# Pairwise field products on one core: all matmuls in 64-row, 32-column tiles, sums and y on one row half beside terms on the other

### What is the reference?

```python
rows, cols = np.triu_indices(32, k=1)          # 496 pairs
p = feat_emb[:, rows, :]                       # [2048, 496, 64], fp32
q = feat_emb[:, cols, :]
pij = jnp.einsum('bpe,dpe,bpd->bp', p, kernel, q)
y = pij @ W.T + b                              # [2048, 256]
```

### Which lines change?

Every terms matmul is cut into four of 32 columns of weights. A round of sums, and a part of y, is cut into its two row halves: one half is issued ahead of a pair of units, the other half behind it, so that each runs on one row half while terms run on the other. Sums and y accumulate all with `stop=False`, and the second half waits for the first. The order of visits and of y parts changes. In each "in" group unit 1 is copied out of PSUM by ScalarE and multiplied by GpSimd, instead of by VectorE. The tail after the last group keeps full-row sums, in 32-column tiles also for y.

```diff
+VISITS = {g + (2 if kind == "in" else 4 if g + 1 in IN_GROUP else 3): g for g, (kind, a, u) in enumerate(GROUPS)}
-Y_AT = {5: [(0, 0), (0, 1)], 6: [(0, 2), (0, 3)], 8: [(1, 0), (1, 1)], 11: [(1, 2), (1, 3)]}
+Y_AT = {27: (0, 0), 28: (0, 1), 29: (0, 2), 34: (0, 3), 35: (1, 0), 36: (1, 1), 37: (1, 2), 38: (1, 3)}
+POOL_UNIT = 1
...
         @block.tensor
...
-                for h in range(2):
-                    v, pr = (a, i // 2) if kind == "quad" else divmod(IN_UNITS[4 * a + i][h][0] // 2, 2)
-                    mm = pe.matmul(terms[n % TERM_RING][:, h, :], k_sb[64 * h:64 * h + 64, at:at + 128],
-                                   x_sb[64 * h:64 * h + 64, x_slot(t, v), pr, :], start=True, stop=True)
-                mm.then_inc(terms_ready, 1)
+            def half_terms(t, g, i, h, done):
...
+                if not done and n >= TERM_RING:
...
+                    if by_pool(*before[1:]):
+                        pe.wait_ge(staged, units_by(True, *before))
+                    else:
+                        pe.wait_ge(products_ready, units_by(False, *before))
+                for q in range(4):
+                    mm = pe.matmul(terms[n % TERM_RING][32 * q:32 * q + 32, h, :],
+                                   k_sb[64 * h:64 * h + 64, at + 32 * q:at + 32 * q + 32],
+                                   x_sb[64 * h:64 * h + 64, x_slot(t, v), pr, :], start=True, stop=True,
+                                   tile_position=(64 * h, 32 * q), skip_group_check=True)
+                if done:
+                    mm.then_inc(terms_ready, 1)
...
+            def sum_rows(t, g, c, rows, at, first):
...
+                for q in range(4):
...
+                    mm = pe.matmul(sums[32 * q:32 * q + 32, :], sel_sb[rows, kind, 28 - r:60 - r], source,
+                                   start=s % BANK_GROUPS == 0 and c == 0 and first, stop=False,
+                                   tile_position=(at, 32 * q), skip_group_check=True)
+                return mm
+
+            def half_sums(t, g, c, h, second):
+                nonlocal rounds
+                if second:
+                    pe.wait_ge(sums_half_done, rounds)
+                elif c == 0:
+                    sum_wait(t, g)
+                mm = sum_rows(t, g, c, slice(64 * h, 64 * h + 64), 64 * h, not second)
+                if not second:
+                    mm.then_inc(sums_half_done, 1)
+                    rounds += 1
+                elif c == 1 or folded(t, g):
+                    mm.then_inc(groups_summed, 1)
...
+            def half_y(t, o, k, h, second):
...
+                for q in range(4):
+                    mm = pe.matmul(y_ps[32 * q:32 * q + 32, :], wt_sb[64 * h:64 * h + 64, k, 128 * o + 32 * q:128 * o + 32 * q + 32],
+                                   pair_sums[64 * h:64 * h + 64, k, :], start=k == 0 and not second, stop=False,
+                                   tile_position=(64 * h, 32 * q), skip_group_check=True)
...
+            def two_units(t, g, i, beside, h):
+                if beside:
+                    beside(h, False)
+                    half_terms(t, g, i, 1 - h, False)
+                    half_terms(t, g, i, h, True)
+                    half_terms(t, g, i + 1, 1 - h, False)
+                    half_terms(t, g, i + 1, h, True)
+                    beside(1 - h, True)
+                else:
+                    for j in range(i, i + 2):
+                        half_terms(t, g, j, 0, False)
+                        half_terms(t, g, j, 1, True)
...
             for t in range(TILES):
                 for g in range(G):
                     wait_inputs(t, g)
...
+                    which = (t, VISITS[g]) if g in VISITS else (t - 1, VISITS.get(g + G))
+                    part = (t, *Y_AT[g]) if g in Y_AT else (t - 1, *Y_AT.get(g + G, ()))
+                    if which[0] < 0 or which[1] is None:
+                        two_units(t, g, 0, None, 0)
+                    else:
+                        two_units(t, g, 0, partial(half_sums, *which, 0), rounds % 2)
+                    if which[0] >= 0 and which[1] is not None and not folded(*which):
+                        two_units(t, g, 2, partial(half_sums, *which, 1), rounds % 2)
+                    elif part[0] >= 0 and len(part) == 3:
+                        two_units(t, g, 2, partial(half_y, *part), parts % 2)
+                    else:
+                        two_units(t, g, 2, None, 0)
...
         @block.vector
...
                     for i in range(GROUP):
+                        if by_pool(g, i):
+                            continue
...
         @block.gpsimd
...
+                    if GROUPS[g][0] == "in":
+                        done = units_by(True, t, g, POOL_UNIT)
+                        pool.wait_ge(in_landed, 16 * done)
+                        pool.wait_ge(staged, done)
+                        to = products[:, (G * t + g) % PRODUCT_RING, POOL_UNIT]
+                        nc.gpsimd.tensor_tensor(to, to, inner_x[:, POOL_UNIT], ALU.mult).then_inc(pool_products_ready, 1)
...
         @block.scalar
...
+            def take_out(t, a):
+                g = IN_GROUP[a]
...
+                act.wait_ge(terms_ready, N * t + GROUP * g + POOL_UNIT + 1)
+                nc.scalar.copy(products[:, (G * t + g) % PRODUCT_RING, POOL_UNIT],
+                               terms[(N * t + GROUP * g + POOL_UNIT) % TERM_RING][:, :, :]).then_inc(staged, 1)
```

More of the change, by code:

```diff
@@ L8 @@
 from contextlib import ExitStack
+from functools import partial
 import concourse.bass as bass
@@ L50 @@
 IN_UNITS = list(zip(EVEN_CHUNKS, ODD_CHUNKS))
-VISITS = sorted((g + (3 if GROUPS[g][0] == "quad" else 1), [g]) for g in range(G))
-Y_AT = {5: [(0, 0), (0, 1)], 6: [(0, 2), (0, 3)], 8: [(1, 0), (1, 1)], 11: [(1, 2), (1, 3)]}
-SUM_ORDER = [g for _, groups in VISITS for g in groups]
+VISITS = {g + (2 if kind == "in" else 4 if g + 1 in IN_GROUP else 3): g for g, (kind, a, u) in enumerate(GROUPS)}
+VISITS = dict(sorted(VISITS.items()))
+Y_AT = {27: (0, 0), 28: (0, 1), 29: (0, 2), 34: (0, 3), 35: (1, 0), 36: (1, 1), 37: (1, 2), 38: (1, 3)}
+SUM_ORDER = list(VISITS.values())
 LAST_UNFOLDED = (29, 30)
+POOL_UNIT = 1
 def folded(t, g):
@@ L70, in summed, with by_pool, units_by @@
     return G * t + SUM_ORDER.index(g) + 1
+def by_pool(g, i):
+    return GROUPS[g][0] == "in" and i == POOL_UNIT
+def units_by(pool, t, g, i):
+    mine = [(h, j) for h in range(G) for j in range(GROUP) if by_pool(h, j) == pool]
+    return len(mine) * t + sum(unit <= (g, i) for unit in mine)
 def pair_index(i, j):
@@ L154, in bass_pair_interactions @@
         terms_ready = sem("terms_ready")
+        staged = sem("staged")
         products_ready = sem("products_ready")
+        pool_products_ready = sem("pool_products_ready")
         folds_ready = sem("folds_ready")
+        sums_half_done = sem("sums_half_done")
         groups_summed = sem("groups_summed")
         sums_saved = sem("sums_saved")
+        y_half_done = sem("y_half_done")
         y_ready = sem("y_ready")
@@ L168, in wait_x, with wait_products @@
             eng.wait_ge(x_landed[x_slot(t, v)], 16 * ((QUADS * t + v) // X_RING + 1))
+        def wait_products(eng, t, g):
+            eng.wait_ge(products_ready, units_by(False, t, g, GROUP))
+            if units_by(True, t, g, GROUP):
+                eng.wait_ge(pool_products_ready, units_by(True, t, g, GROUP))
         block = ctx.enter_context(nc.Block())
@@ L177, in load_x @@
                 if free:
-                    sp.wait_ge(terms_ready, free)
+                    sp.wait_ge(terms_ready, N * free[0] + GROUP * (free[1] + 1))
                 sp.dma_start(x_sb[:, x_slot(t, v)], x[t, v]).then_inc(x_landed[x_slot(t, v)], 16)
@@ L184, in load_quad @@
                 if free:
-                    sp.wait_ge(products_ready, free)
+                    wait_products(sp, *free)
                 sp.dma_start(quad_x[:, u], x_quads[t, u]).then_inc(quad_landed[u], 16)
@@ L203, in _ @@
             for t in range(TILES):
-                after_a, after_b, after_c = (N * t + GROUP * (g + 1) for g in IN_GROUP)
+                after_a, after_b, after_c = ((t, g) for g in IN_GROUP)
                 load_x(t, 5, after_a)
@@ L215, in _ @@
                 for u in range(QUADS - 1):
-                    load_quad(t + 1, u, N * t + GROUP * (FIRST_OF_V[7] + u + 1))
-                load_x(t + 1, 4, N * (t + 1))
+                    load_quad(t + 1, u, (t, FIRST_OF_V[7] + u))
+                load_x(t + 1, 4, (t, G - 1))
         @block.tensor
@@ L230, in wait_inputs @@
                         wait_x(pe, t, v)
-            def unit_terms(t, g, i):
+            def half_terms(t, g, i, h, done):
                 n = N * t + GROUP * g + i
@@ L235, in unit_terms @@
                 at = 128 * (GROUP * g + i)
-                if n >= TERM_RING:
-                    pe.wait_ge(products_ready, n - TERM_RING + 1)
-                for h in range(2):
```

(124 more changed lines are left out.)

### Where does the old version spend its time?

One profiled execution on the slowest core, in us unless ns is written; L12 is line 12 of the kernel. 1 busy time (PEld: TensorE's weight loads), 2 busy tenths in 40 slices (PEclk: granted clock), 3 DMA queues, 4 the chain that ended last, 5 costly groups with the idle time before them and its releaser, 6 DMA issues.

```text
span 642.1 us, 7354 instructions
## 1 busy us (share of the span) xinstructions
PE 629.1 (98%) x3152; PEld 209.3 (33%) x3152; DVE 571.0 (89%) x496; ACT 16.1 (3%) x25; POOL 499.6 (78%) x114
## 2 busy tenths in 40 slices
PE   4999999999999999999999999999999999999997
PEld 2233333333333333333333333333333333333332
DVE  2998899989986889989997789998999687999890
ACT  0000000000000000000000000000000000000001
POOL 0978599879993769978996558995999475899670
PEclk9999999999999999999999999999999999999999
DMA  8992600162105240044302342006320505000000
GB/s 339 425 400 101 230 0 1 58 237 99 66 2 213 54 192 1 0 179 149 132 2 72 141 166 80 1 1 230 131 98 1 187 27 181 1 0 2 1 0 34
DMA packets 13424, 67.94 MB, mean 106 GB/s; under 512 B 1616, under 2 KB 1744, under 8 KB 11344
## 3 DMA queue, kind: packets, MB, share of 16 engines
q1 hardware_dynamic: 10368, 56.63, 23.8%
q10 hardware_dynamic: 3024, 10.84, 4.2%
HBM read 65.37 MB, written 2.10 MB: 105 GB/s over the span
## 4 chain that ended last, share of the span: by engine, by line
PE 98%; DMA 1%; ACT 0%; ACTq 0%; issue 0%
PE terms L240 72%; PE sums L251 21%; PE y_ps L272 4%; DMA bias_sb<-in_bias 1%; PE terms L272 0%; ACT y_sb L357 0%; ACT products L357 0%; ACT pair_sums L353 0%; ACTq L362 0%; ACTq L349 0%; ACTq L359 0%; ACTq L356 0%
## 5 line engine op out<-in xcount | busy, mean ns | idle before, releaser
L342 POOL TENSOR_TENSOR folds<-products 128x2048 f32<-128x2048 f32 x110 | 499.4, 4543 | 122.9 <-DVE products L332 117.3
L332 DVE TENSOR_TENSOR products<-terms,quad_x 128x1024 f32<-128x1024 f32 x448 | 515.7, 1217 | 50.5 <-PE terms L240 49.5
L240 PE MATMUL terms<-x_sb,k_sb 64*128 64x512 f32 x1984 | 472.8, 610 | 8.7 <-DMA bias_sb<-in_bias 8.5
L240 PEld LDWEIGHTS terms<-x_sb,k_sb 64*128 64x128 f32 x1984 | 173.8, 187 | 307.1 <-issue 164.0
L251 PE MATMUL sums<-folds,sel_sb 128*32 128x512 f32 x880 | 117.0, 604 | 0.0
L332 DVE TENSOR_TENSOR products<-terms,inner_x 128x1024 f32<-128x1024 f32 x48 | 55.4, 1217 | 5.8 <-PE terms L240 5.8
L251 PEld LDWEIGHTS sums<-folds,sel_sb 128*32 128x32 f32 x880 | 17.4, 107 | 83.2 <-issue 83.2
L272 PE MATMUL y_ps<-pair_sums,wt_sb 128*128 128x512 f32 x56 | 27.8, 618 | 0.7 <-ACT pair_sums L353 0.7
L251 PE MATMUL sums<-products,sel_sb 128*32 128x512 f32 x224 | 26.4, 593 | 0.0
L353 ACT COPY pair_sums<-sums 128x512 f32<-128x512 f32 x16 | 9.4, 585 | 475.9 <-PE sums L251 475.9
L272 PEld LDWEIGHTS y_ps<-pair_sums,wt_sb 128*128 128x128 f32 x56 | 9.5, 189 | 19.2 <-issue 17.6
## 6 DMA issues: line engine op xcount, KB each, us to landing
inner_x<-in_x_in SPq DMA_DIRECT2D x12, 2048.0 KB, 8.2
x_sb<-in_x SPq DMA_DIRECT2D x32, 512.0 KB, 7.7
quad_x<-in_x_quads SPq DMA_DIRECT2D x28, 512.0 KB, 3.3
k_sb<-in_k ACTq DMA_DIRECT2D x1, 1792.0 KB, 36.3
out_y<-y_sb ACTq DMA_DIRECT2D x7, 256.0 KB, 7.6
k_sb<-in_k ACTq DMA_DIRECT2D x1, 1536.0 KB, 29.2
k_sb<-in_k ACTq DMA_DIRECT2D x1, 1280.0 KB, 24.7
k_sb<-in_k ACTq DMA_DIRECT2D x4, 256.0 KB, 16.7
```

Of the source, the lines that this page charges most:

```text
L240: mm = pe.matmul(terms[n % TERM_RING][:, h, :], k_sb[64 * h:64 * h + 64, at:at + 128], x_sb[64 * h:64 * h + 64, x_slot(t, v), pr, :], star ...
L332: nc.vector.tensor_tensor(products[:, (G * t + g) % PRODUCT_RING, i], terms[n % TERM_RING][:, :, :], xi, ALU.mult).then_inc(products_ready, 1)
L342: nc.gpsimd.tensor_tensor(folds[:, f % FOLD_RING], z[:, :, 0, :], z[:, :, 1, :], ALU.add).then_inc(folds_ready, 1)
```

### What were the times without the change?

| | before |
|---|---|
| time, median of 3 runs | 643.54 us (643.53 to 644.35) |
| the profiled execution | 644.43 us, span 642.1 us |
| TensorE matmuls busy | 629.1 us, 3152 records |
| TensorE weight loads busy | 209.3 us, 3152 records |
| VectorE busy | 571.0 us, 496 records |
| GpSimd busy | 499.6 us |
| ScalarE busy | 16.1 us |
| granted TensorE clock | 1.00 in every stretch |
| chain that ended last | TensorE 98%: terms 72%, sums 21%, y 4% |

### Did it help?

Run time went down by 4.9%.

| | before | after |
|---|---|---|
| time, median | 643.71 us (643.53 to 644.35) | 612.33 us (611.99 to 612.65) |
| span of the profiled execution | 642.1 us | 610.8 us |
| TensorE matmul records | 3152 | 10576 |
| VectorE busy | 571.0 us | 557.6 us |
| VectorE idle (span less busy) | 71.1 us | 53.2 us |

The ratio is 0.9511, 95% interval 0.9494 to 0.9527: faster by 31.4 us. The prediction of 598 us, 587 to 628 us, holds the time; it was 14 us too low.

The account below looks back on a forecast made before the run. The prediction took VectorE to bound the kernel once TensorE needed only 579 us: 557 us of products + 26 us of start and tail + 15 us in groups of six slots = 598 us, range 587 to 628 us.

Parts of the forecast that it names:

- A bare slot is 0.85 us, and sixteen small matmul records fit in it.: On TensorE, a slot without shape switches takes about 0.85 us; 16 matmul records of terms should fit in it twice over.
- The way to the slower side: On TensorE, eight small tiles at once cost what a round of sums cost: 672 us; chance of slower 0.13.
- TensorE alone would need 579 us, so then VectorE decides.: TensorE over the run, equal tiles: 666 x 0.85 = 566 us, plus 13 us of start and tail; VectorE then sets the time.
- VectorE has 484 x 1.15 = 557 us of work.: VectorE's products over the whole run: 484 units at 1.15 us each, 557 us.
- VectorE loses 12 units to ScalarE and GpSimd: VectorE's products over the run: 12 of 496 units go to other engines, leaving 484 x 1.15 = 557 us.
- GpSimd, at some 530 us, stays below: GpSimd's work over the run grows from 499.6 us to some 530 us, still below the 598 us sum.
- 26 us of start and tail stay.: VectorE has nothing to do at the start and the tail: about 26 us, unchanged, added to its work.
- 5.1 us against 4.6 us in groups of six slots, partly hidden by three term buffers: 15 us.: In six-slot groups TensorE needs 5.1 us against 4.6; three term buffers hide part, leaving 15 us added.

### Why the time fell, and where the prediction was off

The kernel took 612.3 us instead of 643.7. The main cause is that sums and y now run on one row half while terms run on the other, in tiles of one shape, so that TensorE no longer changes its tile shape within a group. With the rounds put back over all 128 rows, and everything else of the change kept, the kernel took 638.4 us: 26.1 of the 31.4 us were gone. With 128-column terms put back as well it took 643.0 us, against 643.9 us of the kernel before in the same comparison. So the order of the work, the offload of 12 units (copied by ScalarE and multiplied by GpSimd instead of VectorE) and a shorter start and tail bring 0.9 us together without the tiles, and the 32-column terms 4.6 us more.

A slot is what one unit, one round of sums or one part of y takes of TensorE, 0.86 us when nothing else stands in the way. A group has four units and a round, five slots; with a second round or a part of y it has six.

What the tiles save is TensorE's change of shape. In the kernel with both undone, weight loads of one shape follow each other by 0.43 us, and the last of one shape and the first of the next lie 0.95 us apart; a pair of units with a round takes 2.91 us. With equal widths but 128 rows against 64 it takes 2.87 us (0.99 us between loads across the change, 303.28 to 304.27), with one shape 2.58 us, no more than three bare slots. This matters where a group has a second round or a part of y, because there TensorE sets the pace; in the other groups VectorE does, and its four products take 4.53 us now and took 4.64 before, so the gain is only about 0.1 us a group there.

The Trainium skill, page "TensorEngine Tiling (Array Packing)", section Tiling Modes, says that a change of tiling mode, not of the tile alone, drains TensorE, and that different tiles can load and multiply in parallel. The traces agree with the first, with 0.95 us instead of 0.43 us across a change, and with the second, as terms (587.7 us busy) and sums (227.7 us) overlap within a span of 610.8 us. They show too that a change of width alone counts: with 128-column terms on one row half and 32-column sums on the other, the kernel took 783.6 us, and in the stretches read nothing of different widths overlapped.

The prediction, step by step:

- "A bare slot is 0.85 us, and sixteen small matmul records fit in it." Right. Loads follow by 0.43 us after the change too, and 16 loads pass in 0.18 us in the kernel with rounds over 128 rows. The way to the slower side, 0.99 us for every slot, did not come.
- "TensorE alone would need 579 us, so then VectorE decides." Only partly right. It holds for groups of five slots, where four products take 4.53 us. In those of six TensorE decides, and so VectorE's work could not be added up over all groups.
- "VectorE has 484 x 1.15 = 557 us of work." Right as busy time: 557.6 us. The pace of 1.16 us a product was read as VectorE's own; once TensorE changes shape no more, it is 1.13 us (36 products in 40.84 us).
- "VectorE loses 12 units to ScalarE and GpSimd", taken as 14 us off the sum. This is the step that failed, and with it "GpSimd, at some 530 us, stays below". With all units back on VectorE the new kernel took 609.3 us, 3.0 us less; the offload alone on the kernel before changed nothing (ratio 1.0). In the new kernel VectorE is busy 11 us less with it and waits 14.5 us more. Of that 8.6 us lie ahead of products of the unfolded groups, where it skips unit 1 and waits for the next one (1.08, 0.69 and 0.64 us in the three such groups of a tile), and 5.9 us ahead of other products. TensorE waits as well: it stood idle for 3.4 us in all ahead of the sums of unfolded groups until GpSimd's product came, and never without the offload; the spans differ by 3.4 us. In one such place the product stood on GpSimd behind two folds until 3 us after ScalarE's copy was ready. GpSimd's 531 us looked harmless as a sum, but a fold takes 4.60 us, as long as the four products of a five-slot group (4.53 us), so a further 2.39 us makes it late there: with the offload 31% of the chain that ended last is GpSimd, without it 98% is TensorE.
- "26 us of start and tail stay." They fell to 18.7 us: 7.7 us at the start, since the wait for the constants had moved behind the first terms, and 10.9 us at the tail. The moved wait was part of the change and was overlooked.
- "5.1 us against 4.6 us in groups of six slots, partly hidden by three term buffers: 15 us." The kind is right and the size nearly: with all units on VectorE its idle time between start and tail is 20.1 us (607.4 - 568.7 - 18.6). A group of six slots takes 5.19 us and one of five 4.53, so the difference is 0.66 us and not 0.5. Where y stands beside terms the buffers hide none of it: without 21 parts of y the kernel took 597.8 us, 14.6 us less, 0.69 us each. With the offload the idle time there is 53.2 - 18.7 = 34.5 us.

So that 598 us came within 14 us of the time is in part luck, as the sum had errors that partly met: 14.4 us of waiting that came with the offload, 5.1 us in the groups of six slots, and 7.3 us less at the ends. 598 + 14.4 + 5.1 - 7.3 = 610 us, against the 610.8 us of the span. The profiled execution took 612.6 us, 1.8 us over its span, which the sum left out as well.

The rest of the change is thus worth more than the whole: with all units on VectorE it gives 34.6 us, and the offload takes 3.0 us back.

Left open: no run took away the late product and kept the skipped units, or the other way round, so how much of the 3.0 us is the late product's is read from the waits and not shown by a run. The order of the work may have a part in the 26.1 us, too: with rounds over 128 rows the new order changes shape four times in a group of six slots, and no run put the rounds back over 128 rows in the old order with 32-column terms. Nor was it tried to spread the parts of y so that no two groups of six slots follow each other.

### What carries over to other kernels?

Before small matmuls are set side by side or one after another, bring them to one tile shape, rows and columns: here a change of either left 0.95 to 0.99 us between weight loads instead of 0.43, and matmuls 128 and 32 columns wide did not overlap even on separate rows. When two engines share the limit, size each kind of group by the engine that decides in it, and add up the kinds; an average per engine hides the groups in which the other one waits. Work taken from an engine pays only in groups where that engine decides, and a step that goes through two more engines can come back as a wait if one of them has long instructions in its queue.

### What did the runs show of the hardware?

- Splitting each matmul in four added no issue time that shows: 10576 matmul and as many weight-load records in 597.4 us of busy TensorE, and up to 16 weight loads of 64x32 in 0.18 us (302.39, rounds over 128 rows). The Trainium skill, page "TensorE: Matmul & The Clock Gate", Part 3, gives about 4 ns of issue for each further tile of a packed group; for eight tiles that would be an estimated 28 ns. Here the cadence of 0.43 us with eight tiles is that of two, so no addition shows.
- Widths on separate row halves: 64x128 beside 64x32 cost 171 us (783.6 against 612.3 us). Expected were 25 to 38 us, from the changes of shape in the kernel before; that the halves stop overlapping was missed. From the last load of the one width to the first of the other it is 0.95 us there (weight loads at 399.75 and 400.70), against 0.99 us across a change of rows alone.
- A product of VectorE that never waits takes 1.13 us from start to start (36 in 40.84 us). In the kernel before, in a stretch without a recorded gap, it was 1.16 us.
